# Asking for a second half's row groups two stores earlier, and moving sums, routing and a bias in an eight-stage transformer kernel

## The chip, the core and the metric

The kernel runs on one core of a Trainium2 chip, as one launch. The metric is the device time of that launch in microseconds (us); the time before is the median of three runs. A difference below 0.5% (some 4.4 us) can't be told from no change here.

## The reference

The input is `x` of 2 sequences by 512 rows by 128 columns. A context of 77 rows a sequence is shared by all attention stages. Eight residual stages follow one another, each with a layer norm ahead of it:

```python
x = x + L0_xcond(_layernorm(x), ctx, ...)      # 16-head attention on the context
x = x + L0_ffn(_layernorm(x), ...)             # 8 experts, top 2, gelu, hidden 512
x = x + L1_xcond(_layernorm(x), ctx, ...)      # 16-head attention on the context
x = x + L1_ffn(_layernorm(x), ...)             # 16 experts, top 1, silu gate, plus a shared expert
x = x + L2_xcond(ctx, _layernorm(x), ...)      # windowed attention on the context, tanh
x = x + L2_ffn(_layernorm(x), ...)             # 7 experts, top 2, silu gate, plus a shared expert
x = x + L3_xcond(_layernorm(x), ctx, ...)      # 16-head attention on the context
x = x + L3_ffn(_layernorm(x), ...)             # two layers of local attention and a gated layer
```

The attention ends in `x @ Wo.T + bo`, whose bias the kernel adds. The routed layers take a top 1 or top 2 of the router's logits for each row, run each chosen expert on the row, weigh the results and add them.

## The kernel before

The 1024 rows are eight tiles of 128 rows, kept in SBUF as `x`. The first four tiles are half 0 (one sequence), the last four half 1. The queues of all engines are written out by hand, one program for each engine, and they meet by semaphores alone. Each engine works strictly in the order in which its program issues. The stages in `order` are att 0, moe 0, att 1, moe 1, l2x (woven into moe 1 and moe 2), moe 2, att 2, and two layers of local attention.

**Attention.** `attention(i)` runs over eight tiles `t`. TensorE makes scores, DVE takes the maximum and subtracts (L1810, L1813), ACT exponentiates, TensorE transposes (`turn`, L637), ACT copies, TensorE multiplies with the values (`values`, L648), and DVE divides (`normalise`). After four tiles `turn_out(b)` transposes the result, ACT's `out_hi(b)` copies it to `oT`, and `project(b)` multiplies it with the output weights. `project` first puts the bias into each of its four 128-column pieces by a matmul with `ones` (L665) and then adds the product (L668). DVE's `add(b)` adds the result to `x` (L1827). For att 0 and att 1 half 0 of the routed stage that follows is begun inside the tail: `turn_x` at tile 7, then after the last `values` the `router` (L723), DVE's `rank` (top values, indices, selection), `ranks` on TensorE (L735), DVE's `place` (where each row goes), and POOL's `scatter`.

**Routed stages.** Each half is handled apart. `scatter(m, b)` writes the rows of a half, sorted by expert, to `xs_rows` in HBM by indirect DMAs (L1554), so that each block of 128 rows belongs to one expert. There are NB = 15, 19 and 14 blocks in a half of moe 0, 1 and 2. Blocks are read in row groups of four (`load_group`, L490, into the four slots of `xsl`), transposed (`turn_group`, L778), copied by ACT (`take_group`), and run through the hidden layer (`block_hidden`, L796, L799 or L805) and the output layer (`block_out`, L822), which lags one step, in moe 0 two. DVE copies the outputs to `ysb` (L2065), and when four blocks are there SP stores them (`store_group`, L497). When the last two groups of a half are stored, POOL's `gather(m, b)` fetches for each row its one or two results by indirect DMAs into `yg` (L1566), and DVE's `combine(m, b)` adds them to `x` (L2037 or L2029). Then `next_norm` and `normal` prepare half 0 for the stage that comes next, while half 1 is still streaming. `stream(m, b, at)` exists on TensorE, ACT and DVE. Its dictionary `at` says ahead of which step something else is done. A step is one block in moe 0 and moe 2, two blocks in moe 1.

**SP's queue** sets when loads are asked for. It holds, in one order, the weight fetches (one expert's matrices a block, `fetch`, L479, a ring of nine slots, eight in moe 2), the stores and the row group loads. A load of half 1's first group waits for half 1's scatters, and what stands behind it in the queue waits too. The order is that of this loop, where `k` counts the stored groups of both halves and `nq` is the number of groups in a half (4, 5, 4):

```python
for k, (b, q) in enumerate(both):
    for j in groups[m][q]:
        ...                       # weight fetches whose ring slot this block frees
    store_group(m, b, q)
    while loaded < min(len(both), k + 4) and (loaded < nq or k >= nq - 2):
        load_group(m, *both[loaded])
```

The first four groups are asked for ahead of the loop.

## Time and profile before

| what | value |
|---|---|
| time, median of 3 runs | 878.98 us (878.65 to 883.28) |
| time of the profiled execution | 877.16 us |
| its span, first to last instruction | 875.4 us |
| TensorE busy | 661.6 us, 76% of the span |
| weight loads of TensorE (overlap it) | 569.8 us, 65% |
| DVE busy | 464.4 us, 53% |
| ACT busy | 356.4 us, 41% |
| POOL busy | 228.0 us, 26% |
| mean granted TensorE clock | 0.887 of full |

The profile is one execution. 1.8 us of its time lie outside its span. Busy shares are means over stages with different limits, so they don't say what one stage waits for; that is read from the queues of that stage. The stages lie in the span roughly so: att 0 up to 100 us, moe 0 to 185, att 1 to 267, moe 1 with l2x to 370, moe 2 to 498, att 2 to 580, local attention to the end.

### The profile page before, as it was taken

What the parts mean: (1) busy time and instruction counts of PE and PEld (TensorE: products, weight loads), DVE (VectorE), ACT (ScalarE), POOL (GpSimd) and SP (SyncE); (2) the same over time, 40 slices, a digit from 0 to 9 for tenths busy, and PEclk for the clock granted to TensorE, in tenths of its full rate; (3) what the DMA queues carried; (4) which work ended last, traced back from release to release, by engine and by line L of the source; (5) the groups of instructions that cost most, each with busy time, mean ns of one, the idle gap of its engine ahead of it and who ended that gap; (6) DMA issues with size and microseconds to landing.
All of it is one profiled execution on the core that took longest, in us unless ns stands there. A gap on an engine that the chain in (4) does not pass through costs nothing.

```text
span 875.4 us, 12232 instructions
## 1 busy us (share of the span) xinstructions
PE 661.6 (76%) x4229; PEld 569.8 (65%) x4229; DVE 464.4 (53%) x1202; ACT 356.4 (41%) x750; POOL 228.0 (26%) x165
## 2 busy tenths in 40 slices
PE   5787796777788685676986956977896748867775
PEld 4576696767675664546966855846776648756664
DVE  6875650345544533335534374468876637467432
ACT  0642263444431212312221333426776525655642
POOL 2001330330002101032043030236764066026301
PEclk9999698898896998867997997879998978999998
DMA  5030777620004453335584420111010000000000
GB/s 218 1 115 3 266 240 254 192 76 7 1 1 141 116 171 91 102 103 194 177 273 140 128 71 1 55 54 25 19 25 7 13 13 19 1 19 19 7 13 13
DMA packets 52904, 74.02 MB, mean 85 GB/s; under 512 B 4892, under 2 KB 40298, under 8 KB 52586
## 3 DMA queue, kind: packets, MB, share of 16 engines
q1 hardware_dynamic: 50282, 67.97, 25.1%
q0 software_dynamic: 2560, 5.25, 1.9%
q8 instruction: 35, 0.57, 0.3%
q14 instruction: 27, 0.22, 0.1%
HBM read 57.61 MB, written 11.93 MB: 79 GB/s over the span
## 4 chain that ended last, share of the span: by engine, by line
PE 45%; DVE 22%; ACT 8%; issue 8%; DMA 7%; POOL 7%; SPq 2%; DVEq 0%; POOLq 0%; ACTq 0%
PE ps L822 5%; PE ps L648 5%; DMA xsl<-xs_rows 3%; DVE e_sb L1813 3%; DVE mx L1810 3%; PE ps L805 3%; PE ps L796 3%; PE ps L586 2%; POOL rn L1598 2%; PE ps L637 2%; PE ps L755 2%; ACT e_sb L1209 2%; PE ps L611 2%; PE ps L1015 2%; PE ps L557 2%
## 5 line engine op out<-in xcount | busy, mean ns | idle before, releaser
L1518 POOL TENSOR_TENSOR rstd<-ve,mhalf 128x4 f32<-128x4 f32 x20 | 20.9, 1044 | 271.1 <-DVE ve L1653 236.3
L822 PE MATMUL ps<-wring,prod 128*128 128x128 f32 (+1 forms) x484 | 72.9, 293 | 15.9 <-DVE prod L2057 12.6
L822 PEld LDWEIGHTS ps<-wring,prod 128*128 128x128 f32 (+1 forms) x484 | 65.3, 206 | 17.9 <-DVE prod L2057 17.5
L648 PE MATMUL ps<-v_bd,pT 128*128 128x144 f32 x480 | 71.8, 312 | 1.6 <-ACT pT L1215 1.6
L648 PEld LDWEIGHTS ps<-v_bd,pT 128*128 128x128 f32 x480 | 69.5, 215 | 2.3 <-ACT pT L1215 2.3
L1566 POOL DMA_INDIRECT yg<-y_rows,pos x40 | 38.2, 956 | 116.2 <-issue 80.1
L1598 POOL TENSOR_TENSOR rn<-ssq,mhalf 128x16 f32<-128x16 f32 x16 | 46.5, 2906 | 65.1 <-DVE ssq L2198 65.1
L2057 DVE TENSOR_TENSOR prod<-gate,ps 128x384 f32<-128x384 f32 (+2 forms) x48 | 23.7, 493 | 68.6 <-ACT gate L1327 63.1
L637 PE MATMUL ps<-cst,e_sb 128*128 128x128 f32 x240 | 41.3, 313 | 18.4 <-ACT e_sb L1209 16.3
L1215 ACT ACTIVATE pT<-ps 128x512 f32<-128x512 f32 (+1 forms) x72 | 35.9, 522 | 45.3 <-PE ps L637 45.3
L2065 DVE COPY ysb<-ps 128x128 f32<-128x128 f32 x96 | 26.0, 286 | 49.5 <-PE ps L822 48.8
L1209 ACT ACTIVATE e_sb<-e_sb 128x1232 f32<-128x1232 f32 x24 | 29.5, 1231 | 52.2 <-DVE e_sb L1813 52.2
L1327 ACT ACTIVATE gate<-ps 128x384 f32<-128x384 f32 (+2 forms) x48 | 21.1, 441 | 66.2 <-PE ps L805 47.7
L1554 POOL DMA_INDIRECT xs_rows<-xn,pos x32 | 31.9, 998 | 59.8 <-DVE pos L1957 51.5
L637 PEld LDWEIGHTS ps<-cst,e_sb 128*128 128x128 f32 x240 | 32.5, 161 | 22.9 <-ACT e_sb L1209 19.7
L778 PE MATMUL ps<-cst,xsl 128*128 128x128 f32 x96 | 20.5, 347 | 33.5 <-DMA xsl<-xs_rows 27.4
L805 PE MATMUL ps<-xsT,wring 128*128 128x128 f32 x336 | 44.0, 284 | 0.0
L805 PEld LDWEIGHTS ps<-xsT,wring 128*128 128x128 f32 x336 | 41.9, 200 | 0.5 <-issue 0.5
L969 PE MATMUL ps<-cst,qk 128*128 128x128 f32 x128 | 22.5, 304 | 25.7 <-POOL qk L1609 23.6
L1810 DVE TENSOR_REDUCE mx<-ps 128x16 f32<-128x1232 f32 x24 | 34.5, 1439 | 13.6 <-PE ps L624 13.6
L1320 ACT ACTIVATE prod<-ps,b1s 128x128 f32<-128x128 f32 x120 | 33.8, 370 | 17.8 <-PE ps L796 17.8
L624 PE MATMUL ps<-k_st,qs 128*128 128x308 f32 x96 | 22.2, 358 | 24.0 <-DVE e_sb L1813 16.2
(280 smaller groups left out, 1682.7 us busy)
## 6 DMA issues: line engine op xcount, KB each, us to landing
wring<-in_w SPq DMA_DIRECT2D x29, 544.0 KB, 5.3
wring<-in_w SPq DMA_DIRECT2D x30, 512.0 KB, 5.3
wring<-in_w SPq DMA_DIRECT2D x38, 192.0 KB, 2.5
xsl<-xs_rows SPq DMA_DIRECT2D x20, 256.0 KB, 3.8
y_rows<-ysb SPq DMA_DIRECT2D x20, 256.0 KB, 2.9
v_mix<-v_all SPq DMA_DIRECT2D x28, 128.0 KB, 2.3
...
```

Source lines behind the costliest of these rows:

```text
L637: last = pe.transpose(bank[4 + n % 2][:, (c % 4) * P:(c % 4 + 1) * P], e_sb[:, t % 2, c * P:(c + 1) * P], ident)
L648: last = pe.matmul(bank[7][:, 0:VW], pT[:, t % 2, c * P:(c + 1) * P], v_bd[:, (t // HT) * NC + c, :, :].rearrange("p h d -> p (h d)"), sta ...
L796: last = pe.matmul(dst[:, c * P:(c + 1) * P], w[:, c * P:(c + 1) * P], xb, start=True, stop=True)
L805: last = pe.matmul(bank[hid_bank(m, n) + up][:, c * P:(c + 1) * P], w[:, c0:c0 + P], xb, start=True, stop=True)
L822: last = pe.matmul(y_of(nb_), a, w[0:r, c0 + c * P:c0 + (c + 1) * P], start=(c == 0), stop=(c == CH[m] - 1))
L1209: act.activation(e_sb[:, t % 2, 0:H * L], e_sb[:, t % 2, 0:H * L], ACT.Exp).then_inc(s["exp_done"], 1)
L1215: act.activation(pT[:, t % 2, 4 * k * P:4 * k * P + w], bank[4 + n % 2][:, 0:w], ACT.Copy)\
L1320: last = act.activation(acts[:, n % 3, c * P:(c + 1) * P], bank[hid_bank(m, n)][:, c * P:(c + 1) * P], ACT.Gelu, bias=b1s[:, b, j, c:c + 1])
L1554: pool.indirect_dma_start(xs_rows[b][:, :], bass.IndirectOffsetOnAxis(pos[:, b, k * HT + t:k * HT + t + 1], 0), src, None).then_inc(s_sc[b ...
L1566: pool.indirect_dma_start(yg[:, k, t, :], None, y_rows[b][0:NB[m] * P, :], bass.IndirectOffsetOnAxis(pos[:, b, k * HT + t:k * HT + t + 1], ...
L1598: pool.tensor_tensor(rn[:, n % 2, :], ssq[:, n % 2, :], mhalf[:, 0:2 * LH], ALU.pow).then_inc(s["pool_rn"], 1)
L1810: then(dve.tensor_reduce(m, sp_, AX.X, ALU.max))
```

## The change

There are seven edits. None adds or removes a computed value.

- **Loads.** SP may have loads ahead up to group `k + 5` instead of `k + 4`, and half 1's groups may be asked for from store `nq - 3` on in moe 0 and moe 1 (before: `nq - 2`). In moe 2 that bound stays.
- **Turn of half 1's first group in moe 0.** It stood ahead of `block_out` of the last but one block of half 0, and stands behind it now.
- **Sums of half 0.** `combine`, `next_norm` and `normal` of half 0 move two steps later in the stream of half 1 (moe 1: `combine` and `next_norm` from ahead of the stream to step 1). The turns and heads that need them move with them.
- **l2x in moe 1.** Scores, mask, weights, turn, context and output move one or two steps later.
- **Router.** In att 0 and att 1 `router(i, 0)` moves from behind the last `values` to tile 7 ahead of the last third of the transposes, and `ranks(i, 0)` ahead of `turn_out(1)`.
- **Rank and choose.** DVE's `rank(i, 0)` moves ahead of the last `normalise`, ACT's `choose(i, 0)` ahead of `out_hi(1)`.
- **Bias.** `project` puts the bias into all 512 columns by one matmul, and in the second half that matmul stands ahead of the wait for `oT`.

```diff
--- before.py
+++ after.py
@@ -516,7 +516,7 @@
                             fetch(m, fetched)
                             fetched += 1
                     store_group(m, b, q)
-                    while loaded < min(len(both), k + 4) and (loaded < nq or k >= nq - 2):
+                    while loaded < min(len(both), k + 5) and (loaded < nq or k >= nq - (3, 3, 2)[m]):
                         load_group(m, *both[loaded])
                         loaded += 1
             for layer in range(DEPTH):
@@ -660,12 +660,11 @@
                     pe.wait_ge(s["brow_ready"], i + 1)
                     if b == 0:
                         pe.wait_ge(s["oT_ready"], 2 * i + 1)
+                    pe.matmul(bank[AO_BANK[b]], ones[:, :], brow[:, :].unsqueeze(1).to_broadcast([1, HT, P]), start=True, stop=False)
+                    pe.wait_ge(s["oT_ready"], 2 * i + b + 1)
                     for k in range(HT):
                         c = slice(k * P, (k + 1) * P)
-                        pe.matmul(bank[AO_BANK[b]][:, c], ones[:, :], brow[:, :], start=True, stop=False)
-                        if k == 0:
-                            pe.wait_ge(s["oT_ready"], 2 * i + b + 1)
-                        last = pe.matmul(bank[AO_BANK[b]][:, c], oT[:, c], aw[:, i, 896:1024], start=False, stop=True)
+                        last = pe.matmul(bank[AO_BANK[b]][:, c], oT[:, c], aw[:, i, 896:1024], start=False, stop=(k == HT - 1))
                     last.then_inc(s["ao_ps"], 1)
 
                 pe.wait_ge(s["v_ready"], VG * (i + 1))
@@ -688,6 +687,8 @@
                         values(t - 1)
                     if t == 5:
                         turn_out(0)
+                    if t == 7 and i in ahead:
+                        router(i, 0)
                     turn(t, (2,))
                     if late_half:
                         turn_x(j, j, 1)
@@ -697,10 +698,8 @@
                 if i == 2:
                     turn_stream(0)
                 else:
-                    router(i, 0)
+                    ranks(i, 0)
                 turn_out(1)
-                if i < 2:
-                    ranks(i, 0)
                 project(1)
 
             def turn_stream(g):
@@ -851,12 +850,12 @@
                         if j % 4 == 0 and j // 4 + 1 < len(groups[m]):
                             turn_group(m, b, j // 4 + 1)
                         block_hidden(m, b, i)
-                    elif m == 0 and b == 0 and i == len(steps[m]):
-                        turn_group(m, 1, 0)
                     if m == 0 and i in BIAS_AT[b]:
                         bias_out(b, BIAS_AT[b].index(i))
                     if i >= lag:
                         block_out(m, b, i - lag)
+                    if m == 0 and b == 0 and i == len(steps[m]):
+                        turn_group(m, 1, 0)
 
             def l2_scores(b):
                 pe.wait_ge(s["m_ready"], 1)
@@ -903,7 +902,7 @@
                     pe.wait_ge(s["v_ready"], 2 * VG)
                     pe.wait_ge(s["brow_ready"], 2)
                     stream(0, 0, {1: lambda: ranks(0, 1)})
-                    stream(0, 1, {12: lambda: turn_x(2, 2, 0)})
+                    stream(0, 1, {14: lambda: turn_x(2, 2, 0)})
                 elif m == 1:
                     shared_hidden(1, 0, range(SHARED[1]))
                     second_head(1)
@@ -914,8 +913,8 @@
                     shared_hidden(1, 1, range(SHARED[1]))
                     shared_out(1, 1)
                     pe.wait_ge(s["sh_added"], 2)
-                    stream(1, 1, {2: lambda: turn_x(L2_HEAD, L2_HEAD, 0), 3: lambda: l2_scores(0), 7: lambda: l2_turn(0),
-                                  8: lambda: l2_context(0), 9: lambda: l2_out(0)})
+                    stream(1, 1, {4: lambda: turn_x(L2_HEAD, L2_HEAD, 0), 5: lambda: l2_scores(0), 8: lambda: l2_turn(0),
+                                  9: lambda: l2_context(0), 10: lambda: l2_out(0)})
                 else:
                     pe.wait_ge(s["e_taken"], block_base[2, 0])
                     turn_x(MOE_HEAD[2], MOE_HEAD[2], 0)
@@ -935,7 +934,7 @@
                     shared_hidden(2, 1, range(SHARED[2]))
                     shared_out(2, 1)
                     pe.wait_ge(s["sh_added"], 4)
-                    stream(2, 1, {7: lambda: turn_x(ATT_HEAD[2], ATT_HEAD[2], 0)})
+                    stream(2, 1, {9: lambda: turn_x(ATT_HEAD[2], ATT_HEAD[2], 0)})
 
             def local():
                 issued = {"k": 0, "out": 0}
@@ -1238,9 +1237,9 @@
                 if i == 2:
                     keep(0)
                     take_stream(0)
-                out_hi(1)
                 if i < 2:
                     choose(i, 0)
+                out_hi(1)
 
             def keep(b):
                 act.wait_ge(s["x_added"], before[("att", 2)] + b + 1)
@@ -1361,15 +1360,15 @@
                     head(MOE_HEAD[0], (1,))
                     choose(0, 1)
                     stream(0, 0, {})
-                    stream(0, 1, {12: lambda: head(ATT_HEAD[1], (0,))})
+                    stream(0, 1, {14: lambda: head(ATT_HEAD[1], (0,))})
                 elif m == 1:
                     shared(1, 0, range(SHARED[1]))
                     head(MOE_HEAD[1], (1,))
                     choose(1, 1)
                     stream(1, 0, {})
                     shared(1, 1, range(SHARED[1]))
-                    stream(1, 1, {2: lambda: head(L2_HEAD, (0,)), 5: lambda: l2_exp(0), 7: lambda: l2_turned(0),
-                                  8: lambda: l2_context(0)})
+                    stream(1, 1, {4: lambda: head(L2_HEAD, (0,)), 6: lambda: l2_exp(0), 8: lambda: l2_turned(0),
+                                  9: lambda: l2_context(0)})
                     l2_tanh(0)
                 else:
                     head(MOE_HEAD[2], (0,))
@@ -1380,7 +1379,7 @@
                     stream(2, 0, {0: lambda: l2_turned(1), 1: lambda: l2_context(1), 3: lambda: l2_tanh(1),
                                   6: lambda: head(MOE_HEAD[2], (1,))})
                     shared(2, 1, range(SHARED[2]))
-                    stream(2, 1, {7: lambda: head(ATT_HEAD[2], (0,))})
+                    stream(2, 1, {9: lambda: head(ATT_HEAD[2], (0,))})
                     choose(2, 1)
 
             def local():
@@ -1856,11 +1855,12 @@
                 normalise(NT - 2)
                 if i == 2:
                     normal_stream(0)
+                else:
+                    rank(i, 0)
                 normalise(NT - 1)
                 if i == 2:
                     low_stream(0)
                 else:
-                    rank(i, 0)
                     if i == 1:
                         weigh(1, 0)
                         scale(0)
@@ -2117,7 +2117,7 @@
 
                     stream(0, 0, {1: second_place, 3: lambda: weigh(0, 1), 5: keys_split, 6: lambda: keys_stacked(range(2)),
                                   7: lambda: keys_stacked(range(2, HG)), 8: lambda: add_bias(0), 10: masks})
-                    stream(0, 1, {8: lambda: combine(0, 0), 9: lambda: next_norm(0), 10: lambda: normal(ATT_HEAD[1], 0),
+                    stream(0, 1, {10: lambda: combine(0, 0), 11: lambda: next_norm(0), 12: lambda: normal(ATT_HEAD[1], 0),
                                   15: lambda: add_bias(1)})
                 elif m == 1:
                     statistics(1)
@@ -2131,9 +2131,13 @@
                     stream(1, 0, {1: lambda: place(1, 1), 4: l2_map})
                     shared(1, 1, range(SHARED[1]))
                     add_shared(1, 1)
-                    combine(1, 0)
-                    next_norm(1)
-                    stream(1, 1, {1: lambda: normal(L2_HEAD, 0), 4: lambda: l2_mask(0), 6: lambda: l2_weights(0)})
+
+
+                    def first_sum():
+                        combine(1, 0)
+                        next_norm(1)
+
+                    stream(1, 1, {1: first_sum, 3: lambda: normal(L2_HEAD, 0), 5: lambda: l2_mask(0), 7: lambda: l2_weights(0)})
                     l2_add(0)
                 else:
                     normal(MOE_HEAD[2], 0)
@@ -2157,7 +2161,7 @@
                                   12: lambda: keys_stacked(range(2, HG))})
                     shared(2, 1, range(SHARED[2]))
                     add_shared(2, 1)
-                    stream(2, 1, {3: lambda: combine(2, 0), 4: lambda: next_norm(2), 5: lambda: normal(ATT_HEAD[2], 0)})
+                    stream(2, 1, {5: lambda: combine(2, 0), 6: lambda: next_norm(2), 7: lambda: normal(ATT_HEAD[2], 0)})
 
             def local():
                 statistics(1)
```

## Rows read from the trace of the kernel before

**Rows 1.** The page: the span, and the chain that ended last by engine.

```profile
span 875.4 us, 12232 instructions
...
PE 45%; DVE 22%; ACT 8%; issue 8%; DMA 7%; POOL 7%; SPq 2%; DVEq 0%; POOLq 0%; ACTq 0%
```

**Rows 2.** Waits of the whole span: total us, times, longest us.

```profile
PE ps L778 <- DMA xsl<-xs_rows: 27.4, 7, 6.3
```

**Rows 3.** Timeline, moe 0 where the halves join: start, us, engine, what [idle before <- releaser].

```profile
127.85 6.68 SPq L479 DMA_DIRECT2D wring<-in_w  x6
...
135.11 1.23 SPq L490 DMA_DIRECT2D xsl<-xs_rows  x2
...
141.49 1.11 PE L778 MATMUL ps<-cst,xsl 128*128 128x128 f32 x4 [6.27 <-DMA xsl<-xs_rows]
...
142.39 3.62 PE L822 MATMUL ps<-wring,prod 128*128 128x128 f32 x16
...
153.26 0.98 POOL L1566 DMA_INDIRECT yg<-y_rows,pos  x1 [33.22 <-DMA y_rows<-ysb]
...
154.66 1.06 PE L822 MATMUL ps<-wring,prod 128*128 128x128 f32 x8
```

**Rows 4.** Timeline of moe 0, second half, its last group.

```profile
162.04 0.94 POOL L1566 DMA_INDIRECT yg<-y_rows,pos  x1 [0.30 <-issue]
165.92 0.90 PE L778 MATMUL ps<-cst,xsl 128*128 128x128 f32 x3 [4.85 <-DMA xsl<-xs_rows]
```

**Rows 5.** Busy time by engine, clock, DMA share and GB/s, 135 to 140 us.

```profile
135.00:140.00 5.00, 0.22 (x2) 0.03 (x1) 0.29 (x1) 0.50 (x2) 0.00 (x0) 0.96 1.03 364
```

**Rows 6.** Timeline of SP's queue in moe 1.

```profile
303.90 0.49 SPq L490 DMA_DIRECT2D xsl<-xs_rows  x1
...
312.30 5.92 SPq L479 DMA_DIRECT2D wring<-in_w  x6
...
323.42 0.43 SPq L497 DMA_DIRECT2D y_rows<-ysb  x1
...
344.46 0.51 SPq L490 DMA_DIRECT2D xsl<-xs_rows  x1
```

**Rows 7.** Timeline of moe 1, last group of half 0, and half 1's start.

```profile
307.19 0.90 PE L778 MATMUL ps<-cst,xsl 128*128 128x128 f32 x3 [4.79 <-DMA xsl<-xs_rows]
...
336.28 0.71 PE L822 MATMUL ps<-wring,prod 128*128 128x128 f32 x4 [3.82 <-DVE prod L2057]
```

**Rows 8.** Timeline of moe 1, half 1, its last two groups.

```profile
348.42 1.11 PE L778 MATMUL ps<-cst,xsl 128*128 128x128 f32 x4 [4.22 <-DMA xsl<-xs_rows]
...
358.03 0.90 PE L778 MATMUL ps<-cst,xsl 128*128 128x128 f32 x3 [4.89 <-DMA xsl<-xs_rows]
```

**Rows 9.** Timeline of moe 2 where the halves join, and half 1's fourth output.

```profile
452.33 0.93 SPq L490 DMA_DIRECT2D xsl<-xs_rows  x2
...
455.57 0.43 SPq L497 DMA_DIRECT2D y_rows<-ysb  x1
...
475.35 1.65 PE L822 MATMUL ps<-wring,prod 128*128 128x128 f32 x6 [6.97 <-DVE prod L2057]
```

**Rows 10.** Timeline of att 0's tail.

```profile
77.09 2.69 PE L648 MATMUL ps<-v_bd,pT 128*128 128x144 f32 x20 [0.55 <-ACT pT L1215]
...
79.62 0.95 PE L723 MATMUL ps<-rw,acc 128*128 128x8 f32 x8
...
82.71 0.19 PE L735 MATMUL ps<-selb,below 128*128 128x32 bf16 x1 [1.59 <-DVE selb L1935]
...
87.40 0.69 DVE L1827 TENSOR_TENSOR x<-x,ps 128x512 f32<-128x512 f32 x1 [1.70 <-PE ps L668]
```

**Rows 11.** Timeline of att 0, `project(0)` at tile 6.

```profile
62.59 0.46 PE L665 MATMUL ps<-brow,ones 1*128 1x128 f32 x2 [0.31 <-ACT oT L1205]
...
65.99 0.69 DVE L1827 TENSOR_TENSOR x<-x,ps 128x512 f32<-128x512 f32 x1 [4.30 <-PE ps L668]
```

**Rows 12.** One line's instructions: duration ns min/median/max, first and last start.

```profile
L1071 PE MATMUL ps<-b2row,ones x8: 587/624/692, 679.1 to 865.6; 1*128 1x512 f32 x8
```

## The prediction, made before the changed kernel was run

> **What bounds the kernel now.** I read the page first. The chain that ended last is under half TensorE [rows 1], and no engine is the bound of the whole, so each stage has to be read by itself. The view of waits comes next, for the one wait that the first edit speaks of: TensorE waits seven times for a row group, 27.4 us in all [rows 2]. Five of these waits are in the timelines: 6.27 and 4.85 us in moe 0 [rows 3, 4], 4.79, 4.22 and 4.89 us in moe 1 [rows 7, 8]. They make 25.0 us, and the other two 2.4 us together. A second cost stands behind each. At full clock sixteen records of L822 take twice 1.06 us. The sixteen behind the 6.27 us wait took 3.62 us [rows 3], so the granted clock was at the lower of its two levels (1.2 instead of 2.4 GHz) after an idle stretch, and that cost 1.5 us more.
>
> Why do the groups come late? The queue of SP tells it. At the join of moe 0 six weight fetches were issued from 127.85 us on, and the loads of half 1's first two groups only at 135.11, when TensorE had nothing left to do. They landed 6.3 us later [rows 3], while the DMA engines moved 364 GB/s at a share of 1.03, which is full [rows 5]. The load behind moe 1's first wait was asked for at 303.90 and landed 3.3 us later [rows 6, 7]. So a load costs 3 to 4 us on a free queue and 6 to 7 us behind weights.
>
> There are two waits of another kind, for gathered results. DVE stands in `combine` until the gather has landed, and TensorE then stands for DVE's product: 3.82 us in moe 1 [rows 7], 6.97 us in moe 2 [rows 9]. Last, in the attention tails TensorE waits 1.59 us for the selection, and DVE waits for `project` [rows 10, 11].
>
> **The change, part by part.**
>
> *Loads and the join in moe 0.* With `nq - 3` and `k + 5` SP asks for half 1's first two groups after store 1 instead of store 2. Store 1 stands right ahead of the six fetches of 127.85 us [rows 3], so they go out at about 127 us. Free they land by 131, four us before TensorE needs them. The third group is asked for where the first two are now (135) and lands by 142, the fourth a store later. TensorE needs them some 6 and 13 us after the join. So the 6.27 and 4.85 us go, 1.2 us (half of the two small waits) too, and about 1.5 us of low clock behind each long wait: 6.3 + 4.9 + 1.2 + 3.0 = 15.4 us. Putting `block_out` ahead of the turn costs nothing, as it is ready work; if the load were late after all it would cover one block, about 1 us. The loads push the fetches behind them back by 1.23 us of SP's time, which the ring of nine blocks at some 2 us each hides.
>
> *The sum in moe 0.* The gather starts when store 3 has landed, now 153.26 us, and its last issue is at 162.04, so 8.8 us and 3 to 5 us of landing [rows 3, 4]. Both the store and half 1 come earlier by about the same 7 to 8 us. TensorE now meets no wait of its own under which DVE could stand; the two steps by which `combine` moves are worth about 4 us (a step is two groups of eight records at 1.06 us less their overlap, an estimate from [rows 3]). By my walk DVE enters at step 10 and waits 2 to 5 us; two output banks let TensorE run on for some 3.5 us. I give back 0.4 us. Bounds: 0 and 5 us. Net 15 us.
>
> *moe 1, half 0.* Its fifth group is asked for after store 0 instead of store 1 (303.90), about 5.5 us earlier, so the 4.79 us wait and its slow stretch go, 6.3 us. But SP itself becomes late: six fetches take 5.92 us [rows 6], 1.0 us and more apiece, and a step of two blocks is only about 1.5 us. Stores 1 and 2 go out late, and DVE may not overwrite `ysb` before they have landed. I give back 1.7 us; bounds 0 and 4. Net 4.6 us.
>
> *moe 1, half 1.* Its last two loads each go out one store earlier (the first is 344.46 now [rows 6]). The three waits 3.82, 4.22 and 4.89 us are 12.9 us, with 1.3 us of low clock behind each 16.8 us. What is late next: (a) the gather. Store 4 (323.42 [rows 6]) is bound by SP's fetches, so it gains less than the stream does, about 1 us less. With `combine` at step 1 one product is out before DVE stands, so 2.3 of the 3.8 us remain. (b) The l2x chain: norm, turn, scores, mask, exp, weights, turn, context, output must pass DVE, ACT and TensorE in turn, with some 16 us of latency, inside eleven steps that now last about 2 us each. I find 1.2 us of wait at its turn. (c) Lower clock after these, 2 us, and l2x's matmuls, of which now a part ends in time that a wait would have taken anyway, 1.8 us; both are estimates. 16.8 - 2.3 - 1.2 - 3.8 = 9.5 us. Bounds: 3 us if the chain takes each step, 15 us if nothing returns. l2x's output moves to the last step, but the tanh that follows it still fits under the last `block_out`.
>
> *moe 2.* The bound `nq - 2` stays, and SP still stands for the last scatter until 452.33 us with store 3 behind it (455.57 [rows 9]). Three loads instead of two stand ahead of that store, so it and the gather come 0.5 us later. `combine` moves two steps, about 4 us of stream. The 6.97 us become 3.0; the low clock behind it (six records in 1.65 us [rows 9]) mostly stays. Net 4.0 us; bounds 2 and 8.
>
> *Tails of attention.* Before, in att 0: `values` ends near 79.6, router 0.95 us, transposes, wait 1.59 us, `ranks` at 82.71, then `project` until DVE adds at 87.40 [rows 10]: 4.4 us for four bias and four product groups, 0.55 us each. After, the router's 0.95 us are spent a little earlier, unchanged. `rank` on DVE took from the router's end (80.6) to 82.7, 2.1 us, and now lies under the 2.69 us of the last `values`, so the 1.59 us go. Three waits are put ahead of other work by this: DVE's for the router ahead of the last `normalise`, ACT's for the gap ahead of `out_hi(1)`, TensorE's for the selection ahead of `turn_out(1)`. All three are met before the last `values` ends, which that other work needs anyway; if `rank` took longer than `values`, each us over would delay the tail by as much. One bias matmul of 512 columns is two records of about 0.62 us by [rows 12], and lies under ACT's copy of `oT`, so four groups, 2.2 us, go. Against that, `turn_out` now has ACT's copy exposed, some 0.9 us, and `normalise` behind `ranks`, 0.7 us. Net 2.2 us, and as much in att 1; att 2 has no routing and saves 2.0 us. Bounds for each 1.0 and 3.4. Sum 6.4 us. The scatters start earlier by about 1.7 us in att 0, which covers most of the way to the stream. In `project(0)` eight groups took 62.59 to 65.99, 0.42 us each, and DVE waited 4.30 us for them [rows 11]. Four groups (1.7 us) become one of 0.9 us, 0.8 us three times, 2.4 us.
>
> **Sum.** 15.0 + 4.6 + 9.5 + 4.0 + 6.4 + 2.4 = 41.9 us. The profiled execution took 877.2 us and would take 835.3; the median stands 1.8 us above it, so 878.98 - 41.9 = 837 us.
>
> **Rivals.**
>
> *B, the chains behind the waits take over.* For it: in moe 1 and moe 2 TensorE already stands for DVE's product behind a gather [rows 7, 9], and removing a load wait doesn't move a gather that SP's queue holds. Against: both sums were moved later. If moe 1's second half gives 2 us, moe 2 nothing and moe 0 11 us, 15.5 us less is saved: 853 us.
>
> *C, the DMA engines become the bound of moe 0.* Half 1 moves 15 x 512 KB of weights, some 2 MB of rows in and out and 0.5 MB gathered, 10.4 MB. At the 364 GB/s of [rows 5] that is 28.5 us, against about 30 us of TensorE's steps. Six weight blocks fetched ahead speak against it. If that lead is used up, 5 to 8 us come back in moe 0: 844 us. The Trainium skill ("DMA: Bandwidth & Descriptors", section Specifications) puts the HBM limit of a core at about 358 GB/s; by it the same bytes would take 29.1 us, an estimate. The trace's 364 GB/s is close to it.
>
> *D, the loads don't get earlier in effect.* They could land as late as before because they still share the engines with weights. For it: 364 GB/s. Against: they now stand ahead of the burst. Only the tails (8.8 us) and the moved sums (about 5) would gain, 14 us: 865 us.
>
> *E, slower.* Half 1's first load waits in SP's queue for the scatters, with fetches and stores behind it. In moe 2 it stood so until 452.33 us [rows 9]. If in moe 0 the scatters landed after the load's new turn at 127 us, SP would stand; beyond some 17 us of standing (nine ring blocks) each us stops TensorE. It ends slower only if moe 0 and moe 1 together lose over 42 us: 885 us. The scatters were issued long before.
>
> *F, nothing comes back.* The upper bounds of all parts are 0.4 + 1.7 + 5.5 + 4 + 3.4 = 15 us more: 822 us.
>
> **How the numbers follow.** A (this forecast, 829 to 846 us) 0.55, B 0.22, C 0.10, D 0.05, E 0.04, F 0.04. Leaving out E, F and D's end, the range is 826 to 862 us. E, and part of D's neighbourhood, are all that isn't faster by over 0.5% (4.4 us, what a measurement can tell from none): faster 0.94, within 0.5% 0.02, slower 0.04.
>
> **What would show each step.** At moe 0's join no wait of TensorE for a row group over 1 us, and L822 sixteen records in about 2.1 us. The wait of L778 on row groups falls from 27.4 us to under 4. In moe 1 the store of half 0's last group moves less than TensorE does, and TensorE's wait for DVE's product stays near 2 us. In moe 2 that wait is near 3 us, and store 3 stands later against its block outputs. `rank` lies under `values`, and `project(1)` takes about 2 us from `oT`. I am wrong if a wait for `yg` in moe 0, or l2x's chain in moe 1, is over 5 us.

## The result and the profile after: 834.4 us, with one step that didn't come

The changed kernel takes 834.41 us (median of 4 runs, 830.22 to 834.96) against 878.82 us of the kernel before on the same chip. The ratio is 0.9495, 95% interval 0.9417 to 0.9574, so the change takes off 44.4 us, or 5.1%. The prediction said 837. The profiled execution took 834.96 us, with a span of 833.1. All rows of before are named by their groups. From `block_out` on, up to some line 1880, line numbers of the changed kernel stand one lower than before: L821 is `block_out` (L822 before), L777 `turn_group`, L667 the product of `project` (L668 before) and L663 its bias (L665 before).

The page of the changed kernel: the span, then the chain that ended last by engine.

```profile
span 833.1 us, 12160 instructions
...
PE 39%; DVE 25%; issue 11%; ACT 9%; POOL 8%; DMA 5%; SPq 2%; DVEq 0%; POOLq 0%; ACTq 0%
```

Beside [rows 1], the largest shares are again TensorE's and DVE's; the chain is shorter. To see where the time came from I cut both executions at records of TensorE that mark the stages. Lengths in us, worked out from the start times in the timelines of before and after (the first stage from the start of the span, the last but one up to the first record of L969, L968 after, in the local layers):

```
stage, from its first record to the next one's                before   after   change  predicted
att 0, to keys_values of moe 0 (L571)                          87.36   84.69    -2.7    -3.0
moe 0, to att 1's scores of tile 0                            103.24   87.83   -15.4   -15.0
att 1, to moe 1's first shared_hidden                          76.80   71.92    -4.9    -3.0
moe 1, half 0, to the second shared_hidden                     48.15   43.08    -5.1    -4.6
moe 1, half 1 with l2x, to moe 2's first shared_hidden         62.02   52.30    -9.7    -9.5
moe 2, half 0                                                  69.06   69.41    +0.4     0
moe 2, half 1, to att 2's scores of tile 0                     58.09   57.87    -0.2    -4.0
att 2, to the local layers                                     86.00   82.13    -3.9    -2.8
local layers, to TensorE's end                                281.11  280.39    -0.7     0
```

The changes add up to 42.2 us, the forecasts to 41.9. In att 0 the table hides something: `project(0)`, the first place there that an edit touches, started at 62.59 us before and at 64.46 after, so 1.9 us were lost ahead of all edits. From `project(0)` to L571 it was 24.77 us before and 20.23 after, 4.5 us less.

The view of waits shows what became of the row groups: 27.4 us [rows 2] are 2.5. Its columns are us in all, times, longest.

```profile
PE ps L821 <- DVE prod L2057: 8.6, 4, 6.9
PE ps L821 <- DVE ysb L2065: 8.3, 5, 2.8
PE ps L777 <- DMA xsl<-xs_rows: 2.5, 2, 1.3
```

The timeline of moe 0 answers to [rows 3]:

```profile
124.29 1.03 SPq L490 DMA_DIRECT2D xsl<-xs_rows  x2
...
126.17 5.96 SPq L479 DMA_DIRECT2D wring<-in_w  x6
...
131.32 1.95 PE L821 MATMUL ps<-wring,prod 128*128 128x128 f32 x16
...
133.11 0.60 PE L777 MATMUL ps<-cst,xsl 128*128 128x128 f32 x4
...
145.46 0.98 POOL L1565 DMA_INDIRECT yg<-y_rows,pos  x1 [28.12 <-DMA y_rows<-ysb]
...
155.44 0.68 DVE L2037 SCALAR_TENSOR_TENSOR x<-yg,g_k,x 128x128 f32<-128x128 f32 x2 [2.61 <-DMA yg<-y_rows,pos]
...
158.70 1.13 PE L821 MATMUL ps<-wring,prod 128*128 128x128 f32 x8 [1.74 <-DVE ysb L2065]
```

The two loads now stand ahead of the six fetches, L777 has no wait in brackets, and the sixteen records of L821 take 1.95 us instead of 3.62. The gather starts 7.8 us earlier than in [rows 3]. DVE still meets it too early (2.61 us) and TensorE waits 1.74 us behind DVE.

The timeline of moe 1 answers to [rows 6, 7, 8], first half 0, then half 1:

```profile
277.85 0.55 PE L777 MATMUL ps<-cst,xsl 128*128 128x128 f32 x3 [1.31 <-DMA xsl<-xs_rows]
...
284.30 0.71 PE L798 MATMUL ps<-xsT,wring 128*128 128x128 f32 x4 [1.10 <-DMA wring<-in_w]
...
309.28 0.68 PE L821 MATMUL ps<-wring,prod 128*128 128x128 f32 x4 [2.78 <-DVE ysb L2065]
...
323.75 0.66 PE L870 MATMUL ps<-cst,sc 128*77 128x128 f32 x4 [1.04 <-DVE sc L2087]
```

Of the 4.79 us that half 0's last row group cost, 1.31 are left, and a wait for weights (1.10 us) is new. In half 1 the two waits for row groups are gone; a wait behind the sum (2.78 us) and one at the turn of l2x (L870, 1.04 us) remain.

The timeline of moe 2's second half answers to [rows 9]:

```profile
414.68 1.48 SPq L490 DMA_DIRECT2D xsl<-xs_rows  x3
...
418.47 0.43 SPq L497 DMA_DIRECT2D y_rows<-ysb  x1
...
425.26 0.99 POOL L1565 DMA_INDIRECT yg<-y_rows,pos  x1 [3.78 <-DMA y_rows<-ysb]
...
434.09 0.94 POOL L1565 DMA_INDIRECT yg<-y_rows,pos  x1 [0.30 <-issue]
...
439.81 1.53 DVE L2037 SCALAR_TENSOR_TENSOR x<-yg,g_k,x 128x128 f32<-128x128 f32 x5 [2.84 <-DMA yg<-y_rows,pos]
...
441.85 1.65 PE L821 MATMUL ps<-wring,prod 128*128 128x128 f32 x6 [6.85 <-DVE prod L2057]
```

The wait of [rows 9], 6.97 us, is 6.85: two steps later, and as long. The last issue of the gather is at 434.09 us and DVE could go on at 439.81, so the last rows took 5.7 us to land. The windows view (busy time of each engine, granted clock, DMA share, GB/s) shows that the DMA engines were nearly full then:

```profile
430.00:437.00 7.00, 5.00 (x45) 4.81 (x44) 1.72 (x5) 1.75 (x4) 3.81 (x5) 1.00 0.93 293
```

SP had issued four weight fetches from 425.92 to 432.7 us, a store at 432.79 and a fetch at 434.46.

And the tail of att 0 answers to [rows 10]; `values` of the last tile starts at 78.55:

```profile
78.55 2.72 PE L648 MATMUL ps<-v_bd,pT 128*128 128x144 f32 x20 [0.47 <-ACT pT L1214]
...
81.95 0.66 PE L656 MATMUL ps<-cst,on 128*128 128x128 f32 x4 [0.50 <-DVE on L1820]
...
82.53 1.12 PE L663 MATMUL ps<-brow,ones 1*128 1x512 f32 x2
...
83.58 1.16 PE L667 MATMUL ps<-aw,oT 128*128 128x128 f32 x8
...
84.69 1.21 PE L571 MATMUL ps<-ctxT,aw 128*96 128x154 f32 x8
```

### The profile page after: what moved, and what is told of

Read it like the earlier page. It is cut to its first block, busy times and chain, and to the rows that moved or that the text cites. A ratio compares the mean times of both kernels' runs of the same rounds, so it can differ in the third digit from the quotient of the medians.

```text
span 833.1 us, 12160 instructions
## 1 busy us (share of the span) xinstructions
PE 642.4 (77%) x4193; PEld 551.0 (66%) x4193; DVE 462.8 (56%) x1202; ACT 356.5 (43%) x750; POOL 227.8 (27%) x165
## 4 chain that ended last, share of the span: by engine, by line
PE 39%; DVE 25%; issue 11%; ACT 9%; POOL 8%; DMA 5%; SPq 2%; DVEq 0%; POOLq 0%; ACTq 0%
PE ps L648 5%; PE ps L821 3%; DVE e_sb L1812 3%; DVE mx L1809 3%; PE ps L804 3%; PE ps L611 2%; PE ps L637 2%; POOL rn L1597 2%; POOL yg L1565 2%; DMA y_rows<-ysb 2%; PE ps L795 2%; PE ps L1014 2%; PE ps L557 2%; ACT e_sb L1208 2%; PE ps L624 2%
## 5 line engine op out<-in xcount | busy, mean ns | idle before, releaser
L821 PE MATMUL ps<-wring,prod 128*128 128x128 f32 (+1 forms) x484 | 70.0, 284 | 17.1 <-DVE prod L2057 8.6
L821 PEld LDWEIGHTS ps<-wring,prod 128*128 128x128 f32 (+1 forms) x484 | 62.0, 197 | 19.6 <-DVE prod L2057 17.1
L648 PE MATMUL ps<-v_bd,pT 128*128 128x144 f32 x480 | 69.7, 305 | 1.5 <-ACT pT L1214 1.5
L648 PEld LDWEIGHTS ps<-v_bd,pT 128*128 128x128 f32 x480 | 67.6, 209 | 2.2 <-ACT pT L1214 2.2
L1208 ACT ACTIVATE e_sb<-e_sb 128x1232 f32<-128x1232 f32 x24 | 29.5, 1231 | 52.3 <-DVE e_sb L1812 52.3
L804 PEld LDWEIGHTS ps<-xsT,wring 128*128 128x128 f32 x336 | 41.9, 200 | 0.5 <-issue 0.5
L2220 DVE TENSOR_REDUCE sum<-ps 128x4 f32<-128x512 f32 x32 | 22.0, 689 | 35.4 <-ACT ps L1414 35.1
L968 PE MATMUL ps<-cst,qk 128*128 128x128 f32 x128 | 23.2, 312 | 23.3 <-POOL qk L1608 21.8
L624 PE MATMUL ps<-k_st,qs 128*128 128x308 f32 x96 | 23.0, 368 | 23.2 <-DVE e_sb L1812 15.7
```

Source lines behind the costliest of these rows:

```text
L624: last = pe.matmul(bank[g][:, 0:GW], qs[:, g, t * P:(t + 1) * P], k_st[:, t // HT, g, :], start=True, stop=True)
L648: last = pe.matmul(bank[7][:, 0:VW], pT[:, t % 2, c * P:(c + 1) * P], v_bd[:, (t // HT) * NC + c, :, :].rearrange("p h d -> p (h d)"), sta ...
L804: last = pe.matmul(bank[hid_bank(m, n) + up][:, c * P:(c + 1) * P], w[:, c0:c0 + P], xb, start=True, stop=True)
L821: last = pe.matmul(y_of(nb_), a, w[0:r, c0 + c * P:c0 + (c + 1) * P], start=(c == 0), stop=(c == CH[m] - 1))
L1208: act.activation(e_sb[:, t % 2, 0:H * L], e_sb[:, t % 2, 0:H * L], ACT.Exp).then_inc(s["exp_done"], 1)
```

## Experiments

The first question was how the gain divides: loads, moved sums, bias, routing. The second was why moe 2 gave nothing, the third why the tails gave more than predicted. Stage lengths below are cut as in the table above, from one profiled execution each, and the local layers, which no edit touches, spread over 276.9 to 283.2 us between executions; so a single stage is read to 1 or 2 us at best, and waits are the better witness. All ratios are to the kernel before on the same chip.

### Loads alone

```diff
 (on the kernel before)
-                    while loaded < min(len(both), k + 4) and (loaded < nq or k >= nq - 2):
+                    while loaded < min(len(both), k + 5) and (loaded < nq or k >= nq - (3, 3, 2)[m]):
...
-                    elif m == 0 and b == 0 and i == len(steps[m]):
-                        turn_group(m, 1, 0)
...
+                    if m == 0 and b == 0 and i == len(steps[m]):
+                        turn_group(m, 1, 0)
```

> The kernel before with the two conditions of the loads and the turn of moe 0's first group of half 1 as changed; sums, routing and bias stay as before. Theory of the prediction (the row groups were late, and their waits are the gain): TensorE's wait for row groups falls from 27.4 us to under 4 as in the changed kernel, and the moe stages give most of what they gave there: moe 0 some 13 us, moe 1 some 12 us, moe 2 nothing; 25 us in all, about 853 us. Rival 1 (the sums' chains take over unless they are moved as well): the sums now stand at a step that comes earlier in time, so DVE's wait for gathered rows grows by what the loads save; moe 0 and moe 1 together give under 15 us, 865 us or more, and TensorE's wait for DVE's product grows to over 20 us. Rival 2 (the loads matter little, the moved sums did it): under 8 us.

Measured: 856.6 us (853.3 to 859.62), ratio 0.9769 (0.9703 to 0.9834), which is 20.3 us off where the prediction's theory wanted 25 and rival 1 under 15. Moe 0 gave 8.3 us, moe 1 6.7 and 7.2 us, moe 2 nothing. TensorE's wait for row groups, by the view of waits:

```profile
PE ps L778 <- DMA xsl<-xs_rows: 2.8, 3, 1.3
PE ps L822 <- DVE prod L2057: 13.3, 5, 7.2
```

The waits for row groups are gone as in the changed kernel, but moe 0 gave only half, where 13 us were expected. Its timeline says why:

```profile
151.12 0.98 POOL L1566 DMA_INDIRECT yg<-y_rows,pos  x1 [28.79 <-DMA y_rows<-ysb]
...
159.03 0.35 DVE L2037 SCALAR_TENSOR_TENSOR x<-yg,g_k,x 128x128 f32<-128x128 f32 x1 [4.86 <-DMA yg<-y_rows,pos]
...
164.25 2.05 PE L822 MATMUL ps<-wring,prod 128*128 128x128 f32 x8 [5.62 <-DVE ysb L2065]
```

DVE enters the sum at its old step, stands 4.86 us and more, TensorE stands 5.62 us behind it, and its next eight records run at the lower level (2.05 us instead of 1.06). That is the mechanism of rival B, and in moe 0 it holds as long as the sum isn't moved.

### Everything but the loads

The diff is the one above, taken back out of the changed kernel.

> The changed kernel with the loads asked for as before (and the turn in its old place); sums, routing and bias stay changed. Theory of the prediction: the seven waits for row groups are back, 25 us or more, and moe 0 and moe 1 give back some 20 us of what they gained; the attention stages keep their 12 us; about 860 us. Rival 1 (sums and loads only act together): the moved sums alone give 1 us or less in the moe stages, 866 us. Rival 2 (the sums alone carry it): under 845 us.

Measured: 861.37 us (859.98 to 862.14), ratio 0.9821 (0.9763 to 0.9879), 15.7 us off. The waits for row groups are back in full:

```profile
PE ps L777 <- DMA xsl<-xs_rows: 29.3, 8, 6.6
```

That is near the 860 us of the prediction's theory; the 866 us of rival 1 lie inside the interval too.

### Bias alone, routing alone

```diff
 (on the kernel before, project)
+                    pe.matmul(bank[AO_BANK[b]], ones[:, :], brow[:, :].unsqueeze(1).to_broadcast([1, HT, P]), start=True, stop=False)
+                    pe.wait_ge(s["oT_ready"], 2 * i + b + 1)
                     for k in range(HT):
                         c = slice(k * P, (k + 1) * P)
-                        pe.matmul(bank[AO_BANK[b]][:, c], ones[:, :], brow[:, :], start=True, stop=False)
-                        if k == 0:
-                            pe.wait_ge(s["oT_ready"], 2 * i + b + 1)
-                        last = pe.matmul(bank[AO_BANK[b]][:, c], oT[:, c], aw[:, i, 896:1024], start=False, stop=True)
+                        last = pe.matmul(bank[AO_BANK[b]][:, c], oT[:, c], aw[:, i, 896:1024], start=False, stop=(k == HT - 1))
```

> The kernel before with only the output bias put in one matmul of 512 columns. Theory 1 (the matmuls saved are the gain, as in the prediction): project(0) and project(1) of the three attention stages get shorter by their missing groups, 0.8 us and some 2 us each, 8 us in all, and DVE's two waits for project shrink by that. Theory 2 (formed from the trace after: the four interleaved groups also ran at the lower of the clock's two levels, and the missing idle lets the stretch run at full clock): 9 to 10 us in all, with the eight product records at under 1.3 us a group of four pairs. Rival (the bias lies under ACT's copy of oT anyway): under 4 us. Together with the routing run, the two should add to the 12 us that the three attention stages gained in the changed kernel.

```diff
 (on the kernel before, attention on TensorE; rank and choose likewise ahead of the last normalise and of out_hi(1))
+                    if t == 7 and i in ahead:
+                        router(i, 0)
                     turn(t, (2,))
...
-                    router(i, 0)
+                    ranks(i, 0)
                 turn_out(1)
-                if i < 2:
-                    ranks(i, 0)
```

> The kernel before with only router, rank, choose and ranks moved ahead. Theory of the prediction: TensorE's wait of 1.59 us for the selection goes in att 0 and as much in att 1, but turn_out's copy and the last normalise are exposed for 1.6 us, so the tails give 0 to 1 us each, and the scatters start some 1.7 us earlier, which no stage shows while half 1's loads are late: 1 us in all. Rival 1 (nothing is exposed in its place): 3 us in all. Rival 2 (rank now delays the last normalise, DVE being in order): slower by 1 to 3 us.

Measured, bias: 865.19 us (864.13 to 867.2), ratio 0.9872 (0.9814 to 0.993), 11.2 us off. Routing: 873.37 us (869.86 to 878.24), ratio 0.9947 (0.9909 to 0.9985), 4.7 us off. So rival 1 of the routing run is the nearer, though its interval begins at 1.3 us. The two add to 15.9 us, as much as the run with everything but the loads (15.7), so in the totals the moved sums show nothing without the loads. The stages show a little more: in that run moe 1's second half is 57.97 us against 62.02 before (62.7 and 64.1 in the bias and routing runs), and moe 0 102.9 against 103.2. With loads (20.3) and the rest (15.7) one gets 36.0 of 44.4 us. Each of these differences has an interval of 3 to 7 us to each side, so the totals alone don't prove that 8 us exist only where loads and sums are moved together. Moe 0 does: 8.3 us with the loads alone, 0.4 without them, 15.4 with both.

For the bias, the timeline of project(0) in att 0 answers to [rows 11]:

```profile
63.34 1.09 PE L663 MATMUL ps<-brow,ones 1*128 1x512 f32 x2 [0.30 <-ACT oT L1204]
64.36 1.16 PE L667 MATMUL ps<-aw,oT 128*128 128x128 f32 x8
...
65.56 0.69 DVE L1826 TENSOR_TENSOR x<-x,ps 128x512 f32<-128x512 f32 x1 [3.12 <-PE ps L667]
```

From the first bias record to DVE's add it took 2.2 us, 3.4 before. The second theory wanted the low clock as the cause; the granted clock was 1.00 in both stretches, so for project(0) it falls. Still the saving is more than that of four matmuls priced alone: the eight product records (four matmuls) start at 64.36 and TensorE's next line at 65.36 us, 0.25 a matmul, and in the kernel before a bias and a product matmul together took 0.83. That asked for the next run.

In att 0's tail the clock does take part, and only both edits together change it. Eight records of L571 behind the tail took 2.26 us before, 2.24 with the routing alone, 2.23 with the bias alone, and 1.21 in the changed kernel. It is 1.21 in each of the nine executions that have both edits, and 2.23 to 2.26 in each of the five that lack one. So the granted clock fell to the lower of its two levels in `project(1)` as long as either the 1.59 us wait or the mixed matmuls were there (0.50 from 85.5 to 87.3 us before; 1.00 from 81.0 to 84.6 us in the changed kernel).

### The bias twice

```diff
 (on the bias run)
+                        if k > 0:
+                            pe.matmul(bank[AO_BANK[b]][:, c], ones[:, :], brow[:, :], start=False, stop=False)
                         last = pe.matmul(bank[AO_BANK[b]][:, c], oT[:, c], aw[:, i, 896:1024], start=False, stop=(k == HT - 1))
```

> The kernel before with the bias in one matmul of 512 columns, and ahead of the second, third and fourth product matmul of project a bias matmul of 128 columns as before; three quarters of the output thus get the bias twice. It tells what the four alternating pairs cost: in the kernel before, project(0) takes 3.40 us at the full granted clock, with one bias matmul 2.2 us. Theory N (the count of matmuls is the cost, 0.29 us a matmul): 2.2 + 3 x 0.29 = 3.0 to 3.1 us, and product records start 0.58 us apart. Theory W (to change between a stationary of one row and one of 128 rows costs each time): product records start 0.83 us apart as in the kernel before, project(0) takes 3.8 us, and the time of the whole is that of the kernel before or 1 to 2 us above it.

Measured: 882.3 us (877.62 to 890.87), ratio 1.0073 (1.0033 to 1.0113): the whole gain is gone and 6 us more, where theory W wanted at most 2 more. Timeline (PEld is TensorE's weight load) and windows:

```profile
65.45 0.49 PE L669 MATMUL ps<-aw,oT 128*128 128x128 f32 x2
65.87 0.29 PEld L668 LDWEIGHTS ps<-brow,ones 1*128 1x128 f32 x2
65.87 0.48 PE L668 MATMUL ps<-brow,ones 1*128 1x128 f32 x2
66.29 0.49 PE L669 MATMUL ps<-aw,oT 128*128 128x128 f32 x2
```

```profile
65.50:68.20 2.70, 2.70 (x15) 1.97 (x15) 0.00 (x0) 0.00 (x0) 0.00 (x0) 1.00 0.00 0
68.30:70.00 1.70, 1.70 (x11) 1.70 (x10) 1.49 (x5) 0.60 (x1) 0.00 (x0) 0.51 0.00 0
```

Product records start 0.84 us apart, not 0.58, at full granted clock, and project(0) takes 3.84 us to TensorE's next line, as theory W had it (3.8). What costs is the alternation of a one-row and a 128-row stationary. Four product matmuls in a row take 1.00 us, 0.25 each (the 0.29 us of the expectation count the tail of the last record as well), so a pair costs 0.34 us more than two of them. That a pair writes the same columns twice is not the reason: the four matmuls of one `block_out` add into the same columns too, and take 0.90 us from their start to the next line's (137.63 to 138.53 us in the changed kernel), less than 0.23 each. The rows of the weight loads suggest the way, which is a reading and not tested further: between matmuls of one kind the load starts 0.10 us ahead of its matmul (L821, 152.68 and 152.78 us in the changed kernel), but at each change of the stationary's rows it starts with it (65.87 above), so that it is not overlapped. Right behind this stretch the granted clock was 0.51. It was 1.00 behind project(0) in the kernel before, so what this run loses beyond the kernel before (from project(0) to L571 it took 28.2 us instead of 24.8) is in part this clock, and not only the pairs.

The Trainium skill ("TensorE: Matmul & The Clock Gate", section LDWEIGHTS (loading the stationary operand)) says that a weight load takes its time by the columns and not by the rows. The loads themselves agree: 184 ns (median) with one row, 190 with 128 in the kernel before. By that rule alone it would not matter which stationary stands first, and a pair would cost 0.5 us, an estimate from the 0.25 us above; the rows show 0.84, and the measurement decides.

### Moe 2: the sum back

```diff
 (on the changed kernel; TensorE and ACT take the turn at 7 again)
-                    stream(2, 1, {5: lambda: combine(2, 0), 6: lambda: next_norm(2), 7: lambda: normal(ATT_HEAD[2], 0)})
+                    stream(2, 1, {3: lambda: combine(2, 0), 4: lambda: next_norm(2), 5: lambda: normal(ATT_HEAD[2], 0)})
```

> The changed kernel with moe 2's sum of half 0 back at steps 3 and 4, its normal at 5 and its turn at 7. Theory of the prediction (the two steps are worth 4 us of stream, so without them the wait grows): TensorE's wait for DVE's product in moe 2's second half goes from 6.85 to about 10 us and the stretch from half 1's shared_hidden to att 2's scores from 57.9 to 61 or 62 us. Theory F (the gather follows the sum: when TensorE stands earlier, SP is held by the ring and doesn't fetch weights beside the gather, which then lands in 2.4 us instead of 5.7): the wait stays between 6 and 7.5 us and the stretch within 1 us of 57.9. Either way the time of the whole is at most 4 us from the changed kernel's 834 us.

Measured: 835.57 us (832.3 to 839.82), ratio 0.954 (0.9474 to 0.9605). Moe 2's second half is 58.84 us, 1.0 more.

```profile
427.05 16.19 SPq L479 DMA_DIRECT2D wring<-in_w  x4
...
435.16 0.95 POOL L1565 DMA_INDIRECT yg<-y_rows,pos  x1 [0.30 <-issue]
...
438.07 1.92 DVE L2037 SCALAR_TENSOR_TENSOR x<-yg,g_k,x 128x128 f32<-128x128 f32 x6 [1.59 <-DMA yg<-y_rows,pos]
...
440.50 1.65 PE L821 MATMUL ps<-wring,prod 128*128 128x128 f32 x6 [8.39 <-DVE prod L2057]
```

The wait is 8.39 us, 1.5 more than the 6.85, where 4 us of stream had been moved. From the last issue to DVE going on it is 2.9 us here and 5.7 in the changed kernel. Here the four fetches are spread over 16.19 us, since the standing TensorE frees no ring block; in the changed kernel four went out from 425.92 to 432.7 and shared the engines with the gather. So the stretch is as theory F had it, the wait a little longer than it said.

One execution each would be thin, but the other runs have the same two orders in moe 2. From the last issue of the gather to DVE going on, and TensorE's wait for DVE's product behind it, in us:

```
                                                     landing                        TensorE's wait
sum at step 3: before, loads, bias, routing,
  bias twice, sum back                               2.4 2.6 2.1 2.5 2.7 2.9        7.0 7.2 6.9 7.0 6.9 8.4
sum at step 5, store unmoved: changed (twice),
  without loads, moe 0's sum back                    5.7 6.1 6.8 6.3                6.9 7.0 7.1 6.4
```

The landing takes 3 to 4 us more in every kernel with the later sum, and the wait stays. In the landing the DMA engines' share was 0.32 in the sum-back run (435.2 to 438.1 us) and 0.80 in the changed kernel (434.0 to 439.8). Fetches and a store (432.79 us) fall into it in the changed kernel; which of the two holds the gather up no run separates.

### Moe 2: the store first, and the gather first

```diff
 (on the changed kernel; store first)
-                    ... (loaded < nq or k >= nq - (3, 3, 2)[m]):
+                    ... (loaded < nq or k >= nq - (3, 3, 1)[m]):
 (gather first, in addition: POOL)
-                if m == 2:
-                    pool.wait_ge(s["sh_added"], 4)
-                    pool.memset(qs[96:P, 0:2, :].bitcast(F32), 1.0).then_inc(s["pool_set"], 1)
-                    pool.wait_ge(s["pool_set"], 4)
                 gather(m, 0)
+                (the same four lines here)
```

> The changed kernel with moe 2's loads of half 1 all put behind store 3 (nq - 1), so that the store no longer stands behind loads that wait for the scatters. Theory S (SP's queue holds the store, and the store starts the gather): store 3 goes out near 410 us instead of 418.5, and the gather starts when POOL is through its memset, about 421.5 instead of 425.3; the wait of 6.85 us falls to about 3 and the whole to about 830 us. Theory F (fetches beside the gather decide): the gather starts earlier but still lands late, and the wait stays over 5.5 us. Rival L (the loads now come late, as store 3 and four loads stand close together): a wait for a row group of 1 to 3 us appears at the first group of half 1 and takes the gain back.

> As the run with the store first, and POOL's memset with its wait for the shared part is also put behind moe 2's first gather. Theory S: the gather starts as soon as POOL has issued the last scatter and store 3 has landed, near 414 us, its last issue is near 424, and DVE finds the rows there at step 5 (432 us in the changed kernel): no wait over 1 us for DVE's product, the stretch of moe 2's second half 51 to 52 us instead of 57.9, and about 827 us. Theory F: the gather's reads still meet fetches, 3 us or more of the wait stay, 830 us or more.

Measured, store first: 829.69 us (828.31 to 834.68), ratio 0.9495 (0.9436 to 0.9555); moe 2's second half 51.36 us, 6.5 shorter. The ratio is that of the changed kernel on its own chip, so the total alone shows no gain; against the sum-back run on this chip it is 5.9 us less, and the half and its waits carry the reading. Its timeline:

```profile
411.64 0.45 SPq L497 DMA_DIRECT2D y_rows<-ysb  x1
...
422.34 0.99 POOL L1565 DMA_INDIRECT yg<-y_rows,pos  x1 [0.27 <-POOL qs L1576]
...
438.36 0.93 PE L821 MATMUL ps<-wring,prod 128*128 128x128 f32 x6 [2.77 <-DVE prod L2057]
```

The store is 6.8 us earlier, the gather 2.9 (POOL's memset is now what it waits for), the wait 2.77 instead of 6.85, and the six records behind it take 0.93 us instead of 1.65. That is 4.1 us of wait; most of the rest is clock, as the records that follow it run at the upper level too. Rival L found nothing to take back.

Gather first: 828.1 us (827.47 to 828.92), ratio 0.9461 (0.9409 to 0.9513), the half 49.13 us.

```profile
411.00 0.49 SPq L497 DMA_DIRECT2D y_rows<-ysb  x1
...
419.07 0.98 POOL L1565 DMA_INDIRECT yg<-y_rows,pos  x1 [9.23 <-issue]
...
433.02 1.52 DVE L2037 SCALAR_TENSOR_TENSOR x<-yg,g_k,x 128x128 f32<-128x128 f32 x5 [0.36 <-DMA yg<-y_rows,pos]
...
435.06 0.94 PE L821 MATMUL ps<-wring,prod 128*128 128x128 f32 x6 [0.48 <-DVE prod L2057]
```

The wait is 0.48 us. The gather started at 419.07 and not at 414 as expected; the store was out at 411.00, but the DMA engines were full until then, and the store ahead of it took 7.4 us to land (windows from 413 to 419 us, and DMA issues from 400 to 425 us with KB each and median us to landing):

```profile
413.00:419.00 6.00, 4.07 (x27) 2.92 (x25) 1.86 (x3) 0.64 (x2) 0.00 (x0) 1.00 1.08 374
```

```profile
y_rows<-ysb SPq DMA_DIRECT2D x1, 256.0 KB, 7.4
```

That the landing of the store held the gather is a reading and not shown; the profile names no releaser there. The last rows landed 5.1 us after their issue in both runs, beside fetches, but early enough to cost little. Att 2 took 83.8 us instead of 82.1, within what stages vary by.

### Moe 0: the sum back; the changed kernel again

```diff
 (on the changed kernel; TensorE and ACT take the turn at 12 again)
-                    stream(0, 1, {10: lambda: combine(0, 0), 11: lambda: next_norm(0), 12: lambda: normal(ATT_HEAD[1], 0),
+                    stream(0, 1, {8: lambda: combine(0, 0), 9: lambda: next_norm(0), 10: lambda: normal(ATT_HEAD[1], 0),
```

> The changed kernel with moe 0's sum back at step 8, its statistics at 9, normal at 10 and turn at 12. Theory T (from the run with the loads alone, where moe 0 gained 8.3 us instead of 15.4: in moe 0 the gather starts when store 3 lands and is not moved by the loads, so a sum two steps earlier makes DVE stand, and TensorE behind it): a wait for DVE's copy or product of 5 to 7 us is back in moe 0, the stage is 93 to 95 us instead of 87.8, and the whole near 840 us. Rival (as in moe 2, the gather follows the sum, and two steps are worth under 1.5 us): moe 0 within 1.5 us of 87.8.

> The changed kernel once more, beside the others on one chip, so that they can be compared directly: 830 to 836 us.

Measured, sum back: 840.41 us (838.79 to 847.27), ratio 0.9598 (0.9533 to 0.9663). The changed kernel again: 837.89 us (834.87 to 839.75, 6 runs), ratio 0.9544 (0.9498 to 0.9589). Moe 0 is 94.3 us with the sum back, and 87.8 and 91.4 us in the two executions of the changed kernel; in the four other runs here that leave moe 0 as changed and change only later stages it is 87.4 to 88.6. With the sum back:

```profile
154.88 0.35 DVE L2037 SCALAR_TENSOR_TENSOR x<-yg,g_k,x 128x128 f32<-128x128 f32 x1 [5.29 <-DMA yg<-y_rows,pos]
...
159.87 2.05 PE L821 MATMUL ps<-wring,prod 128*128 128x128 f32 x8 [5.81 <-DVE ysb L2065]
```

The wait of 5 to 7 us is back (5.81), as theory T had it, and the stage is 5.8 to 6.9 us longer than in five of these six executions, 2.9 longer than in the sixth. The medians on one chip are only 2.5 us apart, with intervals that overlap. What the move is worth is settled in direction by waits and stage, and for the whole not in size. The changed kernel again came out 2 us above the 836 us that were expected at most.

### Sums a step later

```diff
 (on the run with store and gather first, moe 1)
-                    stream(1, 1, {1: first_sum, 3: lambda: normal(L2_HEAD, 0), ...
+                    stream(1, 1, {2: first_sum, 3: lambda: normal(L2_HEAD, 0), ...
 (in addition, moe 0; TensorE takes the turn at 15, ACT at 14 as before)
-                    stream(0, 1, {10: lambda: combine(0, 0), 11: lambda: next_norm(0), 12: lambda: normal(ATT_HEAD[1], 0),
+                    stream(0, 1, {11: lambda: combine(0, 0), 12: lambda: next_norm(0), 13: lambda: normal(ATT_HEAD[1], 0),
```

> The run with store and gather first in moe 2 (828.1 us), and moe 1's first sum at step 2 instead of 1. Theory G (DVE's wait of 1.98 us for the gathered rows and TensorE's of 2.78 us behind it are the sum's place alone): both go, moe 1's second half gets 2 to 3 us shorter (52.8 to 50 or 51), the whole 825 to 826 us. Rival X (l2x's chain has its own pace and now starts a step later with its turn at the same step): the wait at the turn and at scores grows by as much, moe 1 within 1 us.

> As the run before it, and moe 0's sum one step later too (sum 11, statistics 12, normal 13, turn 15). Theory G: DVE's waits for gathered rows in moe 0, 2.61 and 0.70 us in the changed kernel, go, and TensorE's of 1.74 us behind them, so moe 0 gets 1 to 2 us shorter. Rival X: att 1's first turn comes a step later and ACT takes its copy ahead of the last gelu, which costs as much or up to 2 us more.

Measured: 829.22 us (825.88 to 831.87), ratio 0.9443 (0.9397 to 0.949), and 826.73 us (825.2 to 832.75), ratio 0.9434 (0.9385 to 0.9483), 6 runs each. In moe 1 DVE's wait fell to 0.78 us and TensorE's to 1.52, from 2.57 and 3.37 in the run with store and gather first (1.98 and 2.78 in the changed kernel), but the first turn of l2x (L564) waited 0.98 us for it: the half is 52.0 us against 52.8, and against 52.3 in the changed kernel. That is rival X more than G. In moe 0 the longest of DVE's waits for rows fell from 2.3 to 1.1 us, TensorE's 1.8 us behind it are gone, 0.8 us for ACT came instead, and the stage is 87.2 us against 88.6 and 87.9 in the two runs without this edit. Both are within the noise. The last of the four kernels with the store first in moe 2 is the fastest by its median, 11.2 us below the changed kernel on the same chip, and its interval lies below that of the changed kernel (0.9483 against 0.9498).

## Why the prediction was right in most steps, and wrong in one

*Loads and the join in moe 0:* 15.0 us forecast, 15.4 in the first execution and 11.8 in the second, 14.7 to 15.8 in the four other runs with the same moe 0. The mechanism is shown: waits gone, 1.95 us for the sixteen records where 2.1 were forecast, and half of it lost where the sum is not moved. The term "I give back 0.4 us" stood for TensorE's wait behind the gather. It was 1.74 us in the first execution (2.23 in the second, and its next records at the lower level), so this term was sized too small by 1.3 us or more; that the stage still came within 0.4 us is luck.

*moe 1:* 4.6 and 9.5 us forecast, 5.1 and 9.7 measured. In half 0 the late queue of SP shows, but less in the stores (DVE waits 0.8 us for them) than in the weights, for which TensorE waits 1.7 us in all, and in 1.31 us left of the row group's wait. In half 1 TensorE waits 2.78 us behind the sum where 2.3 were forecast, and the l2x turn 1.04 where 1.2 were; 1.5 us for DVE's copies ahead of that turn (322.02 us) were in no term.

*moe 2:* 4.0 us forecast, nothing measured. This step failed. It said that two steps, "about 4 us of stream", come off the wait of 6.97 us, with the gather 0.5 us later. It took the landing of the gather as fixed, and it wasn't: 2.4 us before (last issue at 470.60, DVE going on at 472.97), 5.7 after. The gather also started 0.9 us later against the half's first record, not 0.5. The sum-back run and the ten executions above show what took the forecast's place: while TensorE stands it frees no ring block, SP issues few fetches and no store, and the last rows land in 2 to 3 us; while it runs, they land beside fetches and a store in 6 to 7. Two steps were worth 1.0 us. In addition the store that starts the gather stood behind three loads that wait for scatters. The prediction named that place and priced it at 0.5 us, as the added load; the store-first run shows that the whole queue there is worth 6.5 us.

*Tails and project(0):* 8.8 us forecast for three attention stages, 11.4 by the table, 13.3 if att 0 is counted from `project(0)` on, and 15.9 by the two single runs together. The mis-sized term is the product groups. The forecast took eight groups at 0.55 us and let four go, so four were to remain with 2.2 us; without the alternation, and at full clock, they take 1.0 in att 0's tail (83.58 to L897 at 84.58 us). It is the same in `project(0)`: 1.2 us gained where 0.8 were forecast. The other terms came near: 1.59 us of wait gone, 1.05 us of bias matmul over the copy of `oT` where 0.9 were charged for the copy, 0.50 us for `normalise` where 0.7 were. So the tail of att 0 gave 3.2 us instead of 2.2. Behind it the records of L571 take 1.21 us instead of 2.26, but DVE's next norm takes that back: the first L821 of moe 0 comes 22.7 us after L571 and came 22.9 before. From `values`' last start to L571 it was 10.3 us before, 8.3 with the routing alone, 8.7 with the bias alone, and 6.1 with both; 0.95 us of it is the router, which only moved ahead of that start.

The sum of the stages, 42.2 us against 41.9, is near because moe 2's missing 4 us stood against the 2.6 us more in the attention stages and a few tenths in each of the others. The whole was nearer than its parts, and that is luck. The 2.6 us between 837 and the measured 834.4 come from another term: the forecast added 1.8 us, as the profiled execution of before stood that much below its median, while that of after (834.96) stands 0.6 above its own. On a second chip the changed kernel took off 40.1 us (ratio 0.9544), so 41.9 lies between two measurements. Rival B came true in one place of three, moe 2, and in moe 0 as long as the sum isn't moved. Rival C didn't come: the engines moved 392 GB/s in the window from 135 to 140 us, more than the 364 of [rows 5], and TensorE didn't wait for them. The Trainium skill ("DMA: Bandwidth & Descriptors", section Specifications) has some 358 GB/s as the HBM limit of a core. That window moves rows as well as weights and stands above that figure; here the measurement decides:

```profile
135.00:140.00 5.00, 5.00 (x48) 5.00 (x47) 0.29 (x1) 4.17 (x15) 0.00 (x0) 1.00 1.06 392
```
